# A fused cross-attention, self-attention and expert kernel: order and banks of the cross-only steps, place of z's factors, and who builds the one-hot tables

## The edit

- In the cross-only steps ScalarE does the exponentials of a step in the next one, behind its copies of the transposed shares; the high half of the attention output goes ahead of the next step's work. Statistics and factors of x are made a step earlier. Banks 0 to 3 hold scores and the query product, and each other kind has banks of its own in 4 to 7.
- From step 39, VectorE's statistics and GpSimd's factors of z stand near the head of the step; one two-column power gives both factors. Ranking and counting of tokens are moved towards the last steps, and the loads of the first expert's weights are spread wider.
- The one-hot matrices are made by VectorE alone, in 16 bits, with the eight tiles of a batch innermost; before, ScalarE made six of the eight row matrices by |ramp - row| and 1 - that, clamped at zero.
- In the expert phase every block of a group has its own semaphore for its gather and its scatter.

```diff
-CHOICES = ((LATE, 0, 9), (LATE + 2, 9, 18), (LATE + 6, 18, 24), (LATE + 10, 24, 28), (STEPS - 2, 28, 31),
-           (STEPS, 31, 32))
+FIRST_PIECES = {LATE: (0,), LATE + 2: (1,), LATE + 4: (2,), LATE + 6: (3,), LATE + 8: (4,), LATE + 9: (5,),
+                LATE + 10: (6,), LATE + 11: (7,)}
+CHOICES = ((STEPS - 6, 0, 27), (STEPS - 2, 27, 31), (STEPS, 31, 32))
+COUNTS = {STEPS - 5: (0, 7, 1), STEPS - 4: (7, 15, 1), STEPS - 3: (15, 27, 1), STEPS - 1: (27, 31, 2)}
...
+def own_bank(kind, t, j):
+
+    if kind == "q":
+        return j
+    if kind in ("pt", "val"):
+        return 4 + j % 2
+    odd = {"xt": t, "pv": t + LP - 1, "wo": t + LP + 1}[kind] % 2
+    return 6 + odd
...
+            if i < FF and kind != "s":
+                take((kind, t, j), [own_bank(kind, t, j)])
+            elif kind == "s":
                 take((kind, t, j), [0, 1, 2, 3])
...
+            def factors(i):
+
+                f = tile(i, FF - 1)
+                if f is not None:
+                    pool.wait_ge(s["stat_f"], f + 1)
+                    var = mvf[:, f % 2, 1:2]
+                    pool.tensor_scalar(wf[:, 0:1], var, 1.0 + EPS, EPS * EPS, ALU.mult, ALU.add)
+                    link(pool, "pool_link", linked, pool.tensor_scalar(wf[:, 1:2], var, EPS, None, ALU.add))
+                    need(pool, s["h0_done"], f - 7)
+                    pool.tensor_tensor(rf[:, f % 8, :], wf[:, :], expo[:, :], ALU.pow).then_inc(s["rstd_f"], 1)
...
+                if i > LATE:
+                    factors(i)
...
+            def exponentials(i):
+
+                t = tile(i, 2)
+                if t is not None:
+                    for half in range(2):
+                        act.wait_ge(s["shifted"], 2 * t + half + 1)
+                        shares = pr[:, t % 2, 2 * half:2 * half + 2, :, :]
+                        act.activation(shares, shares, ACT.Exp, scale=SCALE).then_inc(s["exp_done"], 1)
...
+                if 0 < i <= FF:
+                    exponentials(i - 1)
...
+                if i < FF:
+                    high_halves(i)
+                if i >= FF:
+                    exponentials(i)
...
-                    dve.tensor_tensor(is_blk, bc(ramp[:, 0:NBLK], 1, shape), bc(blk[:, k, tiles], 2, shape),
+                    dve.tensor_tensor(is_blk, ramps[:, 0:NBLK, :], bc(blk[:, k, tiles], 1, shape),
                                       ALU.is_equal).then_inc(s["blks"], 1)
                     need(dve, s["tabled"], b - 1)
-                    shape_rows = [P, BATCH - BY_ACT, P]
-                    dve.tensor_tensor(choice["hot_row"][:, b % 2, BY_ACT:BATCH, :], bc(ramp, 1, shape_rows),
-                                      bc(row[:, k, rest_tiles], 2, shape_rows), ALU.is_equal)
+                    dve.tensor_tensor(choice["hot_row"][:, b % 2, :, :], ramps,
+                                      bc(row[:, k, tiles], 1, shape_rows), ALU.is_equal)
                     dve.wait_ge(s["blks"], b + 1)
-                    dve.tensor_tensor(hot_blk, is_blk, bc(number[:, tiles], 2, shape), ALU.mult).then_inc(s["hots"], 1)
+                    dve.tensor_tensor(hot_blk, is_blk, bc(number[:, tiles], 1, shape), ALU.mult).then_inc(s["hots"], 1)
...
-                    last = pe.matmul(ps[:, place["table", 0, 0], 0:NBLK], choice["hot_row"][:, b % 2, n, :],
-                                     choice["hot_blk"][:, b % 2, n, :], start=b == 0 and n == 0,
+                    last = pe.matmul(ps[:, place["table", 0, 0], 0:NBLK], choice["hot_row"][:, b % 2, :, n],
+                                     choice["hot_blk"][:, b % 2, :, n], start=b == 0 and n == 0,
...
-                    need_apart(pool, (s["summed"], g.count(GB, GB)))
+                    need(pool, scattered[GB - 1], g.count(16))
                     for k in range(GB):
+                        need_apart(pool, (s["summed"], g.count(GB, k + 1)))
...
-                    pe.wait_ge(gathered[g.s % 2], g.turns(2, 32, 32))
                     need(pe, s["yk_done"], g.count(KT))
                     for k in range(GB):
+                        pe.wait_ge(gathered[g.s % 2][k], g.turns(2, 16, 16))
```

More of the change, by code:

```diff
@@ L62 @@
     SMALL += _n
-CONST_WIDTHS = (("ranks", E), ("number", NT), ("one", 1), ("ramp", P))
+CONST_WIDTHS = (("ranks", E), ("number", NT), ("ramp", P))
 CONST_PLACES, CONSTS = {}, 0
@@ L301, in build_main @@
                  "lg_mm lg_evac cleared dve_link pool_link "
-                 "consts_done counted gap gap_exp weighed prefixed found blks act_rows hots tabled xg_cleared dist").split()
+                 "consts_done counted gap gap_exp weighed prefixed blks hots tabled xg_cleared").split()
         s = {n: sem(n) for n in names}
@@ L424, in _ @@
                     sp.dma_start(choice["product"][:, 0:3 * P], a["routing_orders"]).then_inc(const_in, 16)
-                if 0 <= i - LATE < CH:
+                for j in FIRST_PIECES.get(i, ()):
                     sp.wait_ge(s["x2_done"], NT)
-                    weights["load"](sp, 0, 0, 0, i - LATE)
+                    weights["load"](sp, 0, 0, 0, j)
             for f in range(NT - FX, NT):
@@ L439, in power @@
                 return pool.tensor_tensor(dst, work, expo[:, 0:1], ALU.pow)
+            def factors(i):
[7 more added lines that the diff above has]
+                    pool.tensor_tensor(rf[:, f % 8, :], wf[:, :], expo[:, :], ALU.pow).then_inc(s["rstd_f"], 1)
+                    pool.wait_ge(s["rstd_f"], f + 1)
+                    pool.tensor_scalar(shift[:, f % 8:f % 8 + 1], mvf[:, f % 2, 0:1], rf[:, f % 8, 1:2], -1.0,
+                                       ALU.mult, ALU.mult).then_inc(s["shift_f"], 1)
             link(pool, "pool_link", linked, pool.memset(expo[:, :], -0.5))
             link(pool, "pool_link", linked, pool.memset(expo2[:, :], -1.0))
+            for t in range(2):
+                pool.wait_ge(s["stat_x"], t + 1)
+                need(pool, s["normed_x"], t - 1)
+                link(pool, "pool_link", linked, power(rx[:, t % 2:t % 2 + 1], mvx[:, t % 2, 1:2], wx[:, :]))
+                pool.tensor_scalar(shift_x[:, t % 2:t % 2 + 1], mvx[:, t % 2, 0:1], rx[:, t % 2:t % 2 + 1], -1.0,
+                                   ALU.mult, ALU.mult).then_inc(s["rstd_x"], 1)
             for i in range(STEPS):
@@ L488, in _ @@
                     pool.tensor_tensor(xc[:, t % 2, :], xc[:, t % 2, :], bo[:, :], ALU.add).then_inc(s["bias_x"], 1)
+                t = tile(i, -1)
+                if t is not None and t > 1:
+                    pool.wait_ge(s["stat_x"], t + 1)
+                    need(pool, s["normed_x"], t - 1)
+                    link(pool, "pool_link", linked, power(rx[:, t % 2:t % 2 + 1], mvx[:, t % 2, 1:2], wx[:, :]))
+                    pool.tensor_scalar(shift_x[:, t % 2:t % 2 + 1], mvx[:, t % 2, 0:1], rx[:, t % 2:t % 2 + 1], -1.0,
+                                       ALU.mult, ALU.mult).then_inc(s["rstd_x"], 1)
                 f = tile(i, FF + 2)
@@ L529, in _ @@
                     pool.memset(groups["xg"][:, :, :, :], 0.0).then_inc(s["xg_cleared"], 1)
-                if 0 <= i - LATE - 1 < CH:
-                    weights["low"](pool, 0, 0, i - LATE - 1)
+                for j in FIRST_PIECES.get(i - 1, ()):
+                    weights["low"](pool, 0, 0, j)
             pool.wait_ge(s["xg_cleared"], 1)
@@ L548, in _, with high_halves @@
             act.activation(wq[0][:, :, :], rq, ACT.Copy).then_inc(s["wq_hi"], 1)
+            def exponentials(i):
[5 more added lines that the diff above has]
+                        act.activation(shares, shares, ACT.Exp, scale=SCALE).then_inc(s["exp_done"], 1)
+            def high_halves(i):
+                t = tile(i, LP)
+                if t is not None:
+                    act.wait_ge(s["pv_mm"], t + 1)
+                    need(act, s["wo_mm"], t)
+                    act.activation(oT[0][:, :, :], parts(bank("pv", t)), ACT.Copy).then_inc(s["o_hi"], 1)
+            act.dma_start(x2[0:TB, 0, 0:P], a["token_sel"]).then_inc(tok_in, 16)
+            act.dma_start(x2[0:TB, 1, :], a["token_mask"]).then_inc(tok_in, 16)
+            act.dma_start(bv, a["L0_xattn_bv"].partition_broadcast(SK)).then_inc(bias_in, 16)
+            act.dma_start(bo[:, :], a["L0_xattn_bo"].partition_broadcast(P)).then_inc(bias_in, 16)
             for i in range(STEPS):
@@ L644, in _ @@
                                        bias=ln2b[:, k:k + 1], scale=ln2w[:, k:k + 1]).then_inc(s["y2_done"], 1)
[L645 to L649, removed]
+                if i >= FF:
+                    high_halves(i)
+                f = tile(i, FF + 5)
+                if f is not None:
+                    act.wait_ge(s["gap"], f + 1)
+                    need(act, s["weighed"], f - 1)
+                    act.activation(ex[:, f % 2:f % 2 + 1], gap[:, :], ACT.Exp).then_inc(s["gap_exp"], 1)
                 piece = weight_piece(i)
@@ L657, in _ @@
                     act.activation(choice["orders"], choice["product"][:, 0:3 * P], ACT.Copy)
```

(84 more changed lines are left out.)

90 lines of the change are left out of this document (25 added, 65 removed).

## What the kernel has to compute

```python
# x: (8, 512, 512), ctx: (8, 77, 512); 16 heads of 32
x = x + xattn(layernorm(x), ctx, ctx)          # softmax over 77 context rows, causal mask (rows 0..76 only)
h = layernorm(x)
# self-attention: its sequence axis is the batch of 8, its batch the 512 positions
ln1 = layer_norm(h, ln1w, ln1b); qkv = ln1 @ Wqkv.T; h1 = h + attn(qkv) @ Wproj.T
t = layer_norm(h1, ln2w, ln2b)
p = softmax(t @ Wr)                            # 8 experts, top 2 of each of 4096 tokens
# tokens in order of (sequence, position) take places in their expert, at most 1280 each
fc1 = gelu(xt @ w1[e]); fc2 = fc1 @ w2[e]
out = x + h1 + scatter_add(fc2 * prob)
```

## The kernel as it stood

| | |
|---|---|
| median of the runs | 1667.84 us |
| the profiled execution's own time | 1665.54 us |
| its span | 1663.7 us |
| TensorE matmul busy | 1512.2 us (91%) |
| VectorE busy | 927.0 us (56%) |
| ScalarE busy | 735.3 us (44%) |
| GpSimd busy | 844.9 us (51%) |
| mean granted TensorE clock | 0.963 |

### One profiled run, no edit

One profiled execution on the slowest core, in us unless ns is written; L12 is line 12 of the kernel. 1 busy time (PEld: TensorE's weight loads), 2 busy tenths in 40 slices (PEclk: granted clock), 3 DMA queues, 4 the chain that ended last, 5 costly groups with the idle time before them and its releaser, 6 DMA issues. The chain is left out here.

```text
span 1663.7 us, 31014 instructions
## 1 busy us (share of the span) xinstructions
PE 1512.2 (91%) x11103; PEld 1318.9 (79%) x11104; DVE 927.0 (56%) x1748; ACT 735.3 (44%) x1480; POOL 844.9 (51%) x985
## 2 busy tenths in 40 slices
PE   7898778999999999998954999999999979999986
PEld 5576767888888888877744988898999869999975
DVE  3756546777766776777765444533333654443361
ACT  2444445555555545555435444432332543343341
POOL 1444444655556556678732446552443656453242
PEclk9999989999999999999976999999999989999998
DMA  6111211221222112222112324342343433442121
GB/s 241 47 47 57 68 52 52 71 70 59 78 77 72 58 60 76 70 94 91 63 55 68 91 57 117 88 104 66 77 89 58 108 85 87 95 109 46 29 40 23
DMA packets 63596, 124.58 MB, mean 75 GB/s; under 512 B 13231, under 2 KB 13647, under 8 KB 62920
## 3 DMA queue, kind: packets, MB, share of 16 engines
q1 hardware_dynamic: 45184, 92.54, 16.8%
q0 software_dynamic: 17920, 29.31, 10.4%
q10 hardware_dynamic: 328, 0.50, 0.1%
HBM read 89.02 MB, written 46.27 MB: 81 GB/s over the span
## 5 line engine op out<-in xcount | busy, mean ns | idle before, releaser
L1361 PEld LDWEIGHTS hidden_ps<-gT,w 128*128 128x128 f32 x2880 | 349.8, 191 | 8.9 <-ACT hT L1280 4.0
L1361 PE MATMUL hidden_ps<-gT,w 128*128 128x256 f32 x2880 | 352.2, 284 | 5.0 <-ACT hT L1280 3.1
L1390 PE MATMUL expert_ps<-w,hT 128*128 128x512 f32 x1440 | 342.6, 398 | 8.1 <-DVE og L1330 8.1
L1390 PEld LDWEIGHTS expert_ps<-w,hT 128*128 128x128 f32 x1440 | 273.0, 191 | 66.1 <-DVE og L1330 8.5
L1305 DVE TENSOR_TENSOR hT<-gl,hT 128x512 fp32r<-128x512 f32 x160 | 130.5, 825 | 249.9 <-ACT hT L1280 244.0
L1165 POOL TENSOR_TENSOR w<-raw,w 128x1024 fp32r<-128x1024 f32 x64 | 155.1, 2435 | 200.2 <-ACT w L1159 199.5
L1278 ACT ACTIVATE gl<-hidden_ps 128x512 f32<-128x512 f32 x160 | 95.7, 598 | 333.9 <-PE hidden_ps L1361 185.1
L1262 POOL DMA_INDIRECT out_dram<-og,idx x80 | 130.3, 1629 | 154.5 <-DVE og L1330 140.9
L1330 DVE TENSOR_SCALAR og<-expert_ps,kept 128x512 f32<-128x512 f32 x80 | 59.1, 749 | 159.7 <-PE expert_ps L1390 156.4
L1288 ACT ACTIVATE gT<-yk 128x256 fp32r<-128x256 f32 x160 | 66.9, 418 | 109.1 <-DVE yk L1316 104.3
L1034 PE MATMUL main_ps<-wqkv_hi,zT 128*128 128x512 f32 x256 | 109.0, 441 | 4.8 <-DVE h L811 4.8
(11 more groups left out here) (179 smaller groups left out, 3214.0 us busy)
## 6 DMA issues: line engine op xcount, KB each, us to landing
raw<-L_ffn_moe_w_dram SPq DMA_DIRECT2D x64, 512.0 KB
normed_tokens<-h SPq DMA_DIRECT2D x128, 65.0 KB
xa<-x_dram SPq DMA_DIRECT2D x32, 256.0 KB, 2.7
xc<-x_dram SPq DMA_DIRECT2D x32, 256.0 KB, 3.0
attended_rows<-x SPq DMA_DIRECT2D x32, 256.0 KB, 2.0
fx<-attended_rows SPq DMA_DIRECT2D x128, 64.0 KB
out_dram<-fx SPq DMA_DIRECT2D x128, 64.0 KB
fx<-qkv_rows_dram SPq DMA_DIRECT2D x1, 1536.0 KB, 6.7
```

The costliest lines, as they stand in the source:

```text
L1361: last = pe.matmul(pH[:, q, f * W:(f + 1) * W], w1[p][l][:, k, cols], xT[g.s % 2][r][:, k, :], start=k == 0 and n == 0, stop=k == KT - 1 a ...
L1390: last = pe.matmul(pY[:, k, :], hT[par][l][:, f, k * P:(k + 1) * P], w2[p][r][:, f, :], start=f == 0 and n == 0, stop=f == FT - 1 and n == 2)
```

## On the chip

Run time went down by 2.3%.

The changed kernel takes 1629.1 us (median, 1628.1 to 1631.2) against 1667.4 us on the same chip: a ratio of 0.9771, 95% interval 0.9754 to 0.9787, 38 us faster. The time lies inside the range of 1620 to 1654 us, but the gain stands in other stages than the prediction put it.

The account below looks back on a forecast made before the run. The prediction took TensorE to bound the cross-only steps and ScalarE to pace the one-hot tables. Savings of 18 + 9 + 3 + 2 = 32 us bring 1667.8 to 1636 us, 8 times in 10 between 1620 and 1654.

Parts of the forecast that it names:

- Cross-only steps: TensorE's hand-over waits from 30 to 290 us, for banks and low halves, shrink and the clock rises: 18 us saved.
- The clock: TensorE's granted clock of 0.94 in the cross-only stretch costs some 12 us over 190 us; counted within the 18 us.
- Steps with both chains: Stage from 259 to 627 us: no gain forecast, 0 us.
- Late steps: TensorE waits only 4.8, 3.7 and 1.4 us around h and z; 3 us saved, with counting moved to idle steps.
- The tables: One-hot tables, 22 us paced by ScalarE: VectorE alone at double rate takes 1.5 us a batch; 9 us counted.
- Experts: Expert phase: 18.7 us of waits for gathers, mostly the gather's own latency; a semaphore per block gives 2 us.
- The slow side: VectorE's exponential waits delay next low halves 1 us in each of 14 steps, one-hots gain nothing: about 1680 us.

## Review

### Why the prediction was right in its total and wrong in its parts

**The total.** 32 us of gain were forecast, 38 us came, within the range. That is in good part luck: of five stages only the one-hot tables came as forecast. Two were forecast too high, the cross-only steps (18 us, measured 8.4) and the experts (2 us, measured -4.1), and two too low, the steps with both chains (0 us, measured 12.2) and the late steps (3 us, measured 10.5), and these misses nearly cancel, 15.7 us too high and 19.7 us too low.

Four causes of similar size made the gain. (z is the normed x with which the second chain begins; each tile has one, and the first of them ends the cross-only steps.) ScalarE's exponentials stand behind the next step's copies in the cross-only steps, which ended 10.2 us earlier (the first z of the second chain at 200.30 us before, 190.09 after); with exponentials and banks of these steps put back it was at 200.08. The transposes of x left the half of the PSUM banks that the share transposes use, from step 14 on: between the attended rows of the 15th and of the 29th tile the change gained 9.6 us, and 1.4 us with this alone undone. Tokens are ranked later, which is worth 8.3 us by the first one-hot. The one-hot tables take 12.8 us instead of 22.2. With one thing undone at a time the kernel took 1647.9 us (bank of x's transposes), 1645.3 us (exponentials) and 1635.6 us (ranking) instead of 1629.1. With the 9.4 us of the tables these losses add up to 51 us, more than the whole gain, because the parts are not independent. About 11 of the 19 us of the x transposes are a loss in the first steps with both chains that the kernel before did not have: there it took 110.5 us, the changed kernel 109.7 us, and the changed kernel with this bank undone 121.6 us. And the exponentials, undone beside the new banks, left the first z at 206.64 us, 6.3 us later than in the kernel before.

**Cross-only steps: right mechanism, too large.** 18 us were forecast from the waits of the share transposes for banks and halves, from earlier statistics of x, and from a clock that would rise. 10.2 us came by the end of these steps, and 8.4 us were left at the fourth tile's z on VectorE (259.29 us before, 250.85 after). The exponentials are the cause: with them and the banks put back, that z was at 260.60 us, although the early statistics stayed; with the banks alone put back it was at 248.03. Keeping the lead through the first steps with both chains needed the move of x's transposes too: with that undone the same z was at 255.17. The banks of their own, which the forecast credited, brought nothing: without them 1628.0 us. With the exponentials late, they only swap 2.9 and 4.0 us of waits for VectorE's two low halves for 5.5 us of waits for ScalarE's copies, and they need the late exponentials: without those the same wait is 16.2 us. The forecast also counted 11.7 us of waits for the low half of x as theirs, and 7.4 us of these lay in the steps with both chains.

**The clock: right in kind, too large.** Some 12 us were named as what a clock of 0.94 costs, with part of them to come back once the gaps close. Between the fourth tile's attended rows and the first z, the same 676 matmuls were busy for 65.2 us at a mean granted clock of 0.93 before and for 61.9 us at 0.96 after. Of the kernels with another part undone, the four that kept the late exponentials had 0.98 to 1.00 there and were busy for 60.8 to 62.4 us; the two with the exponentials in their old place had 0.91 and 0.94 and were busy for 66.2 and 65.1 us. So the late exponentials, and the gaps that they close, gave back 3 to 4 us of busy time there. The next stretch, the first steps with both chains, took a part back: 0.94 and 96.1 us busy before, 0.92 and 97.7 us after, for 840 matmuls. Windows of equal time hide both, since they hold different work: from 110 to 200 us the clock reads 0.94 in both kernels.

**Steps with both chains: the step that failed.** The forecast gave nothing for 259 to 627 us, where TensorE was already busy 196 of 200 us, and the stage gained 12.2 us. The waits were in the trace: 0.2 us each, once for the low half of x and once for the transposed q and k, in each step. Summed over a window of 180 us they are 3.6 us and look like noise. The gaps cost more than their recorded idle time: 0.25 and 0.20 us make 0.45 us, and without them a step is 0.71 us shorter. The undone bank shows the same: its one gap of 0.43 us makes a step 0.63 us longer. What the rest of that cost is was not found; the granted clock was 1.00 with and without the gaps. That the deal of banks did it is shown: with x's transposes back in the lower half, the fifth of five jobs on four banks, one gap of 0.4 us was in each step again and the gain per step was 0.08 us.

**Late steps: undersized.** 3 us forecast, 10.5 us measured. The forecast picked 4.8, 3.7 and 1.4 us of TensorE's waits, read up to 840 us only, and took the counting for a small bonus. Over the whole stage all its waits were 26.0 us before and 16.6 us after. With ranking back in its old steps they were 25.6 us. The largest part is that ranking stood in VectorE's way: ten small chained operations, in front of the sum h that TensorE waits for. In the kernel before one such batch takes 4.7 us on VectorE, nine operations of 0.23 us and one of 2.27:

```profile
745.59 2.27 DVE L706 TENSOR_TENSOR equal<-rest,tops 128x72 f32<-128x72 f32 x1
...
748.69 0.23 DVE L713 TENSOR_TENSOR both<-hot 128x72 f16<-128x72 f32 x1
748.95 0.69 DVE L811 TENSOR_TENSOR h<-main_ps,h 128x512 f32<-128x512 f32 x1
```

TensorE stood idle for 2.33 us until that h was there. With ranking back in its old steps the first one-hot came 8.3 us later (844.39 instead of 836.09 us).

**The tables: right.** 9 us forecast, 9.4 us measured. ScalarE had set the pace, about 2.7 us a batch in the second half of them, and VectorE alone takes 1.41 us. (By the forecast's own rate, 1.5 us for each of eight batches, the tables would save 10 of 22 us and not the 11 it named.) The comparison of 640 elements fell from 820 ns to 486 ns once no operand had 32 bits and the tiles lay innermost, and 1024 elements take 685 ns. The Trainium skill, "VectorE: DVE Perf Modes", section "What auto-detection actually checks", has a two-tensor operation run at double rate if all its tensors are 16-bit with unit step. The trace agrees nearly, by a factor of 1.8: from its start to the next instruction's start the comparison takes 0.74 us before and 0.41 us after. Which of the two edits, type or order, did it was not run apart.

**Experts: wrong sign.** 2 us of gain were forecast from a semaphore per block; TensorE's waits for gathers did fall, by 1.7 us, but the phase lost 4.1 us. At the tail the last scatter comes earlier, and the span ends 9.7 us after VectorE begins the last scaling (1617.6 to 1627.3) instead of 12.1 us (1651.6 to 1663.7). But TensorE stands still for longer at the loop's two jumps back: before it was 0.7 and 0.9 us, and after it a second pause of 1.9 and 2.2 us follows one of 0.7 and 1.0 us. The phase loses 3.4 and 3.7 us there. With one semaphore for both blocks again those losses were 2.7 and 0.8 us and the tail 11.5 us; the kernel took 1627.6 us, no difference that can be measured.

**The slow side.** The fear was that VectorE's wait for late exponentials would delay the next low halves. It did wait 15.9 us for them from 30 to 192 us, but the low halves of the next step stand ahead of that wait in VectorE's order, and TensorE's waits for the low halves there shrank.

### What to carry to other kernels

Count the jobs dealt in turn to a ring of banks: where five in a row share four banks, the last waits for the reader of the first, in every step. Here moving one job was worth about 8 us in the steps with both chains, and giving each kind a bank of its own in the cross-only steps nothing. On an engine that is 98% busy, waits of 0.2 us that return in each step are worth summing over the whole stage, at more than their recorded idle time (here 0.71 us for 0.45). Compare clock and busy time of two kernels over the same work, from one row to the same row, and not over the same microseconds. Undoing one part of a change can cost more than the part brought. Long chains of small operations belong in steps where the engine that does them has nothing that the bounding engine waits for.

### What the runs showed that was not expected

- In the last cross-only steps the same 676 matmuls ran at a mean granted clock of 0.91 to 0.94 with the exponentials in their own step (three kernels) and of 0.96 to 1.00 with them in the next (five kernels).
- Putting x's transposes back into their old banks cost about 11 us in the first steps with both chains, where the kernel before, with the same deal, lost almost nothing to the changed one (110.5 us beside 109.7). Why stays open.
- At the expert loop's jumps back TensorE stands still with nothing to wait for. The pause grew from 0.7 and 0.9 us to 0.7 + 1.9 and 1.0 + 2.2 us, and with one semaphore for both blocks of a group it was 0.6 + 1.0 and 1.1 + 1.0 us. It changed with edits elsewhere in the program; what sets it stays open.
